# Six small transfers per group move from SyncE's queue to ScalarE's

### What is the reference?

```python
def attention_layer(query, key_value):
    Q, K, V = heads(query @ Wq.T + bq), heads(key_value @ Wk.T + bk), heads(key_value @ Wv.T + bv)
    scores = jnp.einsum('bhqd,bhkd->bhqk', Q, K) / np.sqrt(32)
    attn = jax.nn.softmax(scores, axis=-1)
    context = jnp.einsum('bhqk,bhkd->bhqd', attn, V)
    x = merge_heads(context) @ W_o.T + b_o + query
    return layernorm(x) * gamma + beta
```

### What does the change do?

Step E leaves SyncE's table and stands in ScalarE's, behind the step that takes the second half of the products (A1), with none to two other steps between. Its six issues, with the two waits ahead of them, are now made by ScalarE. The transfers themselves, their sources, targets and semaphores stay. The increments of `copies_free` that SyncE made after the wait are dropped; nothing waits on that semaphore.

```diff
--- before.py
+++ after.py
@@ -35,10 +35,10 @@
     "V0 M1 X0 X1 Y9 V1 S0 Y10 Y11 X2 K0 S1 X3 Y0 X4 Y1 S2 K1 X5 S3 X6 Y2 Q M0 Y3 X7 Y4 S4 X8 V2 S5 X9 X10 Y5 Y6 S6 Y7 X11 Y8 S7",
     "V0 X0 Y9 V1 M1 Y10 X1 X2 Y11 S0 K0 S1 K1 X3 Y0 S2 X4 V2 S3 X5 Y1 X6 Y2 M0 Q Y3 S4 O0 X7 S5 X8 Y4 Y5 X9 O1 S6 X10 X11 Y6 Y7 S7 Y8")
 ACT_STEPS = table(
-    "X0 M1 X1 D A1 V0 X2 V1 X3 X4 P0 K0 X5 P1 K1 M0 X6 T0 X7 Q P2 X8 X9 T1 V2 X10 P3 A0 X11",
-    "V0 X0 X1 M1 A1 X2 V1 X3 K0 X4 X5 Q P0 P1 X6 M0 K1 X7 X8 P2 A0 P3 X9 X10 V2 X11",
-    "V0 M1 X0 X1 V1 A1 X2 X3 K0 X4 P0 K1 X5 X6 M0 P1 Q P2 X7 X8 X9 P3 X10 V2 A0 X11",
-    "V0 X0 M1 X1 V1 X2 A1 K0 K1 X3 X4 P0 V2 P1 X5 M0 Q X6 P2 X7 X8 A0 X9 P3 X10 X11")
+    "X0 M1 X1 D A1 V0 E X2 V1 X3 X4 P0 K0 X5 P1 K1 M0 X6 T0 X7 Q P2 X8 X9 T1 V2 X10 P3 A0 X11",
+    "V0 X0 X1 M1 A1 X2 E V1 X3 K0 X4 X5 Q P0 P1 X6 M0 K1 X7 X8 P2 A0 P3 X9 X10 V2 X11",
+    "V0 M1 X0 X1 V1 A1 X2 E X3 K0 X4 P0 K1 X5 X6 M0 P1 Q P2 X7 X8 X9 P3 X10 V2 A0 X11",
+    "V0 X0 M1 X1 V1 X2 A1 K0 E K1 X3 X4 P0 V2 P1 X5 M0 Q X6 P2 X7 X8 A0 X9 P3 X10 X11")
 DVE_STEPS = table(
     "S0 S1 V0 V1 G0 S2 G1 K0 S3 F0 P0 K1 S4 N0 Q S5 F1 N1 S6 P1 V2 N2 S7 N3 P2 N4 P3 N5",
     "V0 S0 V1 S1 K0 S2 S3 P0 Q N0 K1 S4 P1 N1 S5 N2 P2 S6 V2 S7 N3 P3 N4 N5",
@@ -50,10 +50,10 @@
     "X0 X1 X2 X3 X4 X5 X6 X7 X8 P0 P1 X9 X10 P2 X11 P3",
     "B0 X0 B1 X1 X2 X3 P0 X4 P1 X5 X6 X7 X8 P2 X9 P3 X10 X11")
 SP_STEPS = table(
-    "P0 H1 P1 E P2 P3 T0 H0 W T1",
-    "H1 P0 P1 E P2 P3 H0",
-    "P0 P1 H1 P2 P3 L E H0",
-    "H1 P0 P1 E P2 P3 H0")
+    "P0 H1 P1 P2 P3 T0 H0 W T1",
+    "H1 P0 P1 P2 P3 H0",
+    "P0 P1 H1 P2 P3 L H0",
+    "H1 P0 P1 P2 P3 H0")
 
 
 def wait(engine, semaphore, count):
@@ -396,8 +396,6 @@
                     staged = [it.pj(g, last_lo(g, ["K0", "K1", "Q"])) for g in range(UNITS)]
                     taken = [value(k + 1) for _, k in staged]
                     free = [value(it.raw(n)[1]) for n in range(it.n_raw())]
-                quotients_done = [value(it.i * (UNITS * NORM_STEPS) + (g - 3) * NORM_STEPS) for g in range(UNITS)]
-                pv_count = [value(it.i * (2 * UNITS) + 2 * (g - 2)) for g in range(UNITS)]
                 twice = value(it.i * 2 - 2)
                 turned = {t: value(it.pj(0, f"T{t}")[1] + 1) for t in range(2) if it.does(0, f"T{t}")}
                 stored = value(it.i * 32 - 32)
@@ -430,19 +428,6 @@
                                 sp.sem_inc(copies_free, 1)
                             sp.wait_ge(proj_taken[staged[g][0]], taken[g])
                             load_stack(g % 2, 0)
-                        elif kind == "E":
-
-                            if (it.lo, g) != (0, 3):
-                                sp.wait_ge(norm_step, quotients_done[g])
-                                sp.sem_inc(copies_free, 1)
-                            sp.wait_ge(pv_taken, pv_count[g])
-                            for part in range(2):
-                                src = pv_sb[part * DK:(part + 1) * DK, :, :].rearrange("d a (b q) -> d (a b) q", b=2)
-                                sp.dma_start(pv_wide[:, part, :], src).then_inc(wide_loaded, 16)
-                            for j in range(GROUP):
-                                one = pv_sb[2 * DK:2 * DK + 1, :, :]
-                                src = bass.AP(one.tensor, one.offset + j * SQ, [[2 * PAIR, 1], [0, DK], [1, SQ]])
-                                sp.dma_start(pv_wide[j:P:GROUP, 2, :], src).then_inc(wide_loaded, 16)
                         elif kind == "T":
                             sp.wait_ge(proj_taken[it.pj(g, step)[0]], turned[t])
                             sp.dma_start(x1_t[it.i - 2, :, :, t * QH:(t + 1) * QH], yt_sb[:, :, :]).then_inc(yt_stored, 16)
@@ -691,6 +676,19 @@
                 act.wait_ge(pv_done, v * PAIRS + 2 * PER_HEAD * (n + 1))
                 wait(act, wide_loaded, v * (16 * WIDE_DMAS))
                 nc.scalar.activation(pv_sb[:, n, :], pv[0:VCOLS, n, 0:PAIR], ACT.Copy).then_inc(pv_taken, 1)
+
+            def spread_products(it, g):
+
+                if (it.lo, g) != (0, 3):
+                    act.wait_ge(norm_step, it.i * (UNITS * NORM_STEPS) + (g - 3) * NORM_STEPS)
+                act.wait_ge(pv_taken, it.i * (2 * UNITS) + 2 * (g - 2))
+                for part in range(2):
+                    src = pv_sb[part * DK:(part + 1) * DK, :, :].rearrange("d a (b q) -> d (a b) q", b=2)
+                    act.dma_start(pv_wide[:, part, :], src).then_inc(wide_loaded, 16)
+                for j in range(GROUP):
+                    one = pv_sb[2 * DK:2 * DK + 1, :, :]
+                    src = bass.AP(one.tensor, one.offset + j * SQ, [[2 * PAIR, 1], [0, DK], [1, SQ]])
+                    act.dma_start(pv_wide[j:P:GROUP, 2, :], src).then_inc(wide_loaded, 16)
 
             def deviation(i):
 
@@ -729,6 +727,8 @@
                             exponentials(u - 2, n)
                         elif kind == "D":
                             deviation(it.i)
+                        elif kind == "E":
+                            spread_products(it, g)
                         else:
                             split_piece(it, g, pieces[n])
                     if it.tail and g == 3:
```

### What does the profiler show before the change?

One profiled execution on the slowest core, in us unless ns is written; L12 is line 12 of the kernel. 1 busy time (PEld: TensorE's weight loads), 2 busy tenths in 40 slices (PEclk: granted clock), 3 DMA queues, 4 the chain that ended last, 5 costly groups with the idle time before them and its releaser, 6 DMA issues.

```text
span 1510.6 us, 31453 instructions
## 1 busy us (share of the span) xinstructions
PE 1448.7 (96%) x10944; PEld 1392.7 (92%) x10944; DVE 1017.6 (67%) x1504; ACT 1075.5 (71%) x2353; POOL 1092.7 (72%) x953
## 2 busy tenths in 40 slices
PE   5899999999999999999999999999999999999973
PEld 4899999999999999999999999999999999999962
DVE  3456676767767676776767667676776766777663
ACT  3577777777777777777777777777777777777771
POOL 4377776768778776778878777676777867777783
PEclk9899999999999999999999999999999999999996
DMA  6477767667676768777678677667767666776742
GB/s 163 90 139 125 130 110 129 108 113 149 105 129 127 101 122 129 132 134 146 116 131 150 134 136 128 97 119 123 135 94 121 130 97 126 121 129 91 107 69 36
DMA packets 127947, 180.19 MB, mean 119 GB/s; under 512 B 30128, under 2 KB 83504, under 8 KB 127792
## 3 DMA queue, kind: packets, MB, share of 16 engines
q1 hardware_dynamic: 127792, 178.18, 67.7%
HBM read 49.30 MB, written 11.01 MB: 40 GB/s over the span
## 4 chain that ended last, share of the span: by engine, by line
PE 88%; SPq 2%; DMA 2%; ACT 2%; DVE 2%; POOL 1%; issue 1%; DVEq 0%; POOLq 0%; ACTq 0%
PE proj L467 15%; PE proj L468 15%; PE proj L469 15%; PE sc L554 11%; PE pv L569 10%; PE pv L570 9%; PE sc L535 6%; PE sc L536 6%; DMA q_stack<-stage_hi 2%; PE sc L543 2%; SPq L388 1%; DVE row_max L754 1%; DMA pv_wide<-pv_sb 1%; SPq L386 1%; ACT e_ring L687 1%
## 5 line engine op out<-in xcount | busy, mean ns | idle before, releaser
L878 POOL TENSOR_TENSOR e_lo<-e_ring,e_hi 125x448 fp32r<-125x448 f32 x768 | 923.1, 1220 | 317.1 <-ACT e_ring L687 270.7
L754 DVE TENSOR_REDUCE row_max<-sc 112x1 f32<-112x752 f32 x512 | 479.4, 936 | 305.8 <-PE sc L536 304.2
L684 ACT ACTIVATE e_hi<-sc 125x448 fp32r<-125x448 f32 x768 | 420.1, 547 | 115.7 <-PE pv L570 58.5
L687 ACT ACTIVATE e_ring<-sc 125x448 f32<-125x448 f32 x768 | 424.7, 553 | 0.0
L569 PE MATMUL pv<-e_hi,v_sb 125*65 125x224 f32 x1536 | 362.8, 270 | 4.0 <-POOL e_lo L878 3.1
L570 PE MATMUL pv<-e_lo,v_sb 125*65 125x224 f32 x1536 | 357.2, 266 | 0.0
L554 PE MATMUL sc<-q_stack,k_stack 128*125 128x224 f32 x1536 | 284.4, 278 | 7.3 <-ACT e_ring L687 6.7
L554 PEld LDWEIGHTS sc<-q_stack,k_stack 128*125 128x125 f32 x1536 | 236.0, 188 | 19.1 <-ACT e_ring L687 9.8
L467 PE MATMUL proj<-w_hi,c_hi 128*125 128x256 f32 x768 | 218.4, 284 | 14.4 <-POOL w_lo L867 14.3
L569 PEld LDWEIGHTS pv<-e_hi,v_sb 125*65 125x65 f32 x1536 | 210.6, 137 | 9.4 <-issue 6.0
L469 PE MATMUL proj<-w_lo,c_hi 128*125 128x256 f32 x768 | 217.2, 283 | 0.0
(11 more groups left out here) (79 smaller groups left out, 2277.2 us busy)
## 6 DMA issues: line engine op xcount, KB each, us to landing
k_stack<-stage_hi SPq DMA_DIRECT2D x256, 187.5 KB, 4.4
k_stack<-stage_lo SPq DMA_DIRECT2D x128, 187.5 KB, 4.9
raw<-in_ctx_t SPq DMA_DIRECT2D x62, 375.0 KB, 4.2
q_stack<-stage_hi SPq DMA_DIRECT2D x256, 56.0 KB, 4.3
pv_wide<-pv_sb SPq DMA_DIRECT2D x128, 112.0 KB, 2.7
raw<-in_w_pieces SPq DMA_DIRECT2D x28, 256.0 KB, 3.4
q_stack<-stage_lo SPq DMA_DIRECT2D x128, 56.0 KB, 4.0
pv_wide<-pv_sb SPq DMA_DIRECT2D x256, 28.0 KB, 3.7
```

The lines of the kernel that those rows point to most:

```text
L684: nc.scalar.activation(e_hi[:, c % 4, :], src, ACT.Exp, scale=SCALE).then_inc(e_hi_act, 1)
L687: nc.scalar.activation(e_ring[0:KEYS, c % 3, :], src, ACT.Exp, scale=SCALE).then_inc(exp_done, 1)
L754: nc.vector.tensor_reduce(row_max[0:QH, j // 2, qt, j % 2:j % 2 + 1], sc[0:QH, 0:2, 0:SPAN], AX.XY, ALU.max).then_inc(max_done, 1)
L878: nc.gpsimd.tensor_tensor(e_lo[:, c % 4, :], e_ring[0:KEYS, c % 3, :], f32(e_hi[:, c % 4, :]), ALU.subtract).then_inc(e_lo_pool, 1)
```

### How fast was the old version?

| | before |
|---|---|
| median of 3 runs | 1515.31 us (1510.92 to 1515.71) |
| profiled execution, its own time | 1512.26 us |
| span in the profile | 1510.6 us |
| mean granted TensorE clock | 0.986 |
| TensorE busy | 1448.7 us, 96% |
| TensorE weight loads busy | 1392.7 us, 92% |
| VectorE busy | 1017.6 us, 67% |
| ScalarE busy | 1075.5 us, 71% |
| GpSimd busy | 1092.7 us, 72% |

### What was expected?

The prediction took TensorE to bound the kernel, and summed 1515 us before + 115 us of longer waits for the exponentials - 5 us freed on SyncE = 1625 us, range 1560 to 1690 us.

### Faster or slower?

The kernel now needs 12.9% more time.

The changed kernel takes 1710.85 us, median of 3 runs (1702.9 to 1712.2), against 1515.31 us: ratio 1.1287, 95% interval 1.1239 to 1.1335. It is 195 us slower, about 3.1 us for each of the 64 groups.

The account below looks back on a forecast made before the run.

Parts of the forecast that it names:

- TensorE bounds the kernel, ScalarE's total load does not: Whole kernel: TensorE is busy 22.6 us per group; ScalarE rises from 16.8 to 20.9 us, still under TensorE's load.
- An issue costs ScalarE what it cost SyncE: On ScalarE's queue: each issue holds it about 0.6 us, as on SyncE's, and nothing behind it in the program can start.
- the 4.1 us of the forecast: ScalarE's stop per group: 1.28 us for two product issues plus 2.75 us for four sum issues, in one piece.
- SyncE's relief: On SyncE's queue: removing the six issues shortens the kernel by at most 5 us.
- TensorE's longer wait for the exponentials: At TensorE's shifted scores: ScalarE's stop exceeds the margin, estimated at 1.8 us per group, 64 x 1.8 = 115 us.
- The 16.5 us of waits: TensorE's waits on the exponentials before the change, 16.5 us in all, taken as showing the margin was rarely used up.
- near 3 us: First slot: the stop's excess over the margin, larger because the issues stand ahead of the exponentials of pair 2.
- the 1.2 us: Slots other than the first: a stop of 4.1 us exceeds TensorE's margin of about 2.9 us by 1.2 us.
- the excess over a margin: At the two banks of shifted scores: TensorE rides over about 2.9 us of ScalarE's stop; only the rest costs time.
- The exponentials are the only thing TensorE needs of ScalarE in that time: During ScalarE's stop: an unstated assumption; only TensorE's wait for the exponentials was counted, with no term for other waits.
- A wait costs its own length: At TensorE's waits: an unstated assumption that the matmuls behind run no slower; no time was added for that.
- The sum: Whole kernel: 1515 us before, plus 115 us of TensorE's waits, less 5 us freed on SyncE, gives 1625 us.

### Why was the prediction wrong?

The cause of the measured 195 us is that ScalarE's program stands still in one piece in every group, for 3.6 us on average (222 us in 62 places), longer than the work of the other engines can do without it. With the six issues put back on SyncE's queue, and ScalarE only waiting at that place until they were made, the kernel took 1718 us; with the same issues on ScalarE in three pieces it took 1553 us.

An item has four groups, and each engine's table has one row of steps, a slot, for each of them.

- **TensorE bounds the kernel, ScalarE's total load does not.** Right. ScalarE was busy for 63% of the span after the change, and with the issues in three pieces the same total load cost 42 us in place of 195.
- **An issue costs ScalarE what it cost SyncE, about 0.6 us, and nothing behind it starts.** Right: 1.26 us for two and 2.57 us for four, and 3.77 us of idle time behind them, a little less than the 4.1 us of the forecast. The Trainium skill, page "DMA: Bandwidth & Descriptors", section "Issuing engines are not separate DMA queues", says that issuing from several engines saves only the sequencer's time to initiate the DMA, "usually small relative to the DMA itself". The traces agree that the transfers themselves do not change, with 2.6 and 3.8 us to landing against 2.7 and 3.7; but the time to initiate six, 3.8 us, is here as long as the landing of one, and it moved to the engine that could least spare it.
- **SyncE's relief is worth at most 5 us.** Neither shown nor refuted. With SyncE making the six issues again and ScalarE stopped as long, the kernel took 1718 us against 1711; by the ratios, each to a kernel before measured beside it, that is 14 us more, but the intervals touch (1.1324 to 1.1435 and 1.1239 to 1.1335).
- **TensorE's longer wait for the exponentials, 1.8 us in each group, 115 us.** Too high: the matmuls' wait for them grew from 6.7 to 81.6 us, by 75. (The 16.5 us of waits that the forecast counted before the change add the rows of the matmuls and of their weight loads, which are the same stops seen twice; and its own 1.2 us in three slots and 3 us in the first have a mean of 1.65, which gives 106 us.) The "near 3 us" for the first slot was right, with 2.9 us measured, and the 1.2 us was near in the second, with 1.3 to 2.5. What missed is that the same 1.2 us was counted in the third and fourth slots, where TensorE had no wait for the exponentials of 1 us or more: there it stood still for the row maxima instead. Whether it would have waited for the exponentials had these come in time is not shown. That the excess over a margin counts was borne out: with only two of the six issues on ScalarE the loss was 16 us, and a third of it would be 65.
- **The exponentials are the only thing TensorE needs of ScalarE in that time.** The forecast took this without saying so, and this step failed. ScalarE also writes the high parts of the projections; VectorE takes its steps in order, so that its row maxima stand behind them, and TensorE's scores behind these. That wait grew from 9.0 to 63.0 us, by 54. The two growths, 75 + 54 = 129 us, are all of TensorE's longer standstill (61.9 to 191.0 us).
- **A wait costs its own length.** The sum had no term for slower matmuls. This step failed too, and it is why the time lies above the range. TensorE was busy 70.7 us longer with the same work. Around one wait of 2.88 us the granted clock fell to 0.50 (1.2 GHz) and stayed there for some 6 us, so that a key projection took 3.8 us in place of 2.1. By the mean clocks TensorE spent 161 us at the lower level (2 x 0.047 x 1710.4) against 42 before (2 x 0.014 x 1510.6); if it worked throughout, half of the 119 us more is lost, 59 us, an estimate; the other 12 us of busy time are not explained. With the waits of the first two slots filled by repeated matmuls the mean clock rose from 0.953 to 0.981, and the kernel was 25 to 31 us faster though it did more. The Trainium skill, page "TensorE: Matmul & The Clock Gate", section "What's actually happening", says that the clock is set by how busy the array has been recently; by that rule a wait can be paid for again behind it. The traces agree in that the clock fell at 12 of the 15 waits of the first slots; at three, one of them of 2.89 us, it stayed at 1.00.

So 115 us stood near 129 us of standstill by luck: one route was too high by 40 us, another of 54 was left out, and the 71 us of slower matmuls made the miss.

### What carries over to other kernels?

An issue on a compute engine's queue is a standstill of that engine: multiply its length in the queue by the number that stand together, and compare that with the margin at that very place of the program (how much later than now the engine's next result may come before another engine waits for it), not with the engine's idle share. If such issues must be there, spread them between instructions: six in a row cost 195 us, the same six in pairs 42 us.

List everything that the stopped engine feeds, also by way of a third engine that works in order; and where the stop makes TensorE wait, add the slower matmuls behind the wait to the wait itself: here 71 us of them came on top of 129 us of waits.

### What did the runs show of the hardware?

- The granted clock fell at waits as short as these: 0.50 for some 6 us around a wait of 2.88 us (832 us), and 0.58 from 862 to 864 us, behind one of 1.52 us. It did not at every wait: it stayed at 1.00 around one of 1.72 us (808.76 us), and around one of 2.89 us (938.51 us). What tells them apart was not tried.
- ScalarE's queue makes issues while its engine still executes. With a pair of issues placed behind the two instructions of a pair of exponentials, the first issue began at 752.26 us, 0.05 us after the start of the first of these instructions (0.54 us long) and 0.39 us before the start of the second. So an engine is idle for less than the sum of its issues where it has work of its own to finish ahead of them: 0.34 us behind that pair, which held the queue for 1.13 us. Of six issues in a row, which held it for 3.8 us, nearly all is idle time, 3.77 us in the first slot.
- Adding 480 matmuls to TensorE, the busiest engine, in places where it stood still made the changed kernel faster, by 25 to 31 us.
